# An attention pipeline between two recurrences: weight loads moved ahead in the DMA queue, and VectorE's integration chain reordered

### What is the reference?

```python
def _derivative(q, p, drive, coupling, bias):
    dq = q - q ** 3 / 3.0 - p + drive + jnp.tanh(q) @ coupling.T + bias
    dp = EPSILON * (q + ALPHA - BETA * p)
    return (dq, dp)

def _rk4_step(q, p, drive, coupling, bias):          # DT = 0.01, CLAMP = 20
    dq1, dp1 = _derivative(q, p, ...)
    dq2, dp2 = _derivative(q + 0.5 * DT * dq1, p + 0.5 * DT * dp1, ...)
    dq3, dp3 = _derivative(q + 0.5 * DT * dq2, p + 0.5 * DT * dp2, ...)
    dq4, dp4 = _derivative(q + DT * dq3, p + DT * dp3, ...)
    q_next = q + DT / 6.0 * (dq1 + 2 * dq2 + 2 * dq3 + dq4)
    p_next = p + DT / 6.0 * (dp1 + 2 * dp2 + 2 * dp3 + dp4)
    return jnp.clip(q_next, -CLAMP, CLAMP), jnp.clip(p_next, -CLAMP, CLAMP)

# x = x + attention(oscillator trace of x), weights w_q, w_k, w_v, w_o
# x = x + ffn(GRU(x))
```

### What was edited?

In the queue's loop turn the load of wo moves from the front to the end, behind the load of wbuf and the stores of V. On VectorE, the clamp of the state in stage 0 comes before the first sum; the clamp of the slow variable p moves from the end of stage 3 to behind the next argument. The sum S2 is no longer made by two additions on GpSimd but by one multiply-add on VectorE, in stage 2, and the row late and the sum S3 are formed in stage 2 as well, around the base row of the argument. In stage 3 the row Y comes first and the cubic term behind W. The tile S12 goes.

```diff
             for G in range(last_head):
                 g, par, j = G % NH, G % 2, by_block(G)
                 cols = slice(TW * j, TW * j + TW)
-                if G >= 2:
-                    sp.wait_ge(out_mm, G - 1)
-                sp.dma_start(m.wo[par][:], a["wo"][:, g, :]).then_inc(wo_loaded[par], 16)
                 if G + 2 < last_head:
                     nxt = (G + 2) % NH
                     sp.wait_ge(v_mm, G + 1)
...
                 for b in range(B):
                     sp.dma_start(m.V[at:at + TW, g, TW * j // P, b, :], m.vrow[par][TW * b:TW * b + TW, :]
                                  ).then_inc(v_in[par], 16)
+
+                if G >= 2:
+                    sp.wait_ge(out_mm, G - 1)
+                sp.dma_start(m.wo[par][:], a["wo"][:, g, :]).then_inc(wo_loaded[par], 16)
@@ GpSimd
                     tt(m.S1[:], m.U[:, 1, 0:3:2, :], now[:, STATE:5:3, :], ALU.subtract).then_inc(sums, 1)
-                    pool.wait_ge(sums, 5 * u + 3)
-                    pool.wait_ge(v_ready, 4 * u + 3)
-                    tt(m.S12[:], m.S1[:], m.U[:, 2, 0:3:2, :], ALU.add).then_inc(sums, 1)
-                    pool.wait_ge(sums, 5 * u + 4)
-                    tt(m.S2[:], m.S12[:], m.U[:, 2, 0:3:2, :], ALU.add).then_inc(sums, 1)
@@ VectorE, stage 0
+                if u and u <= T:
+                    dve.wait_ge(v_ready, 4 * u + 1)
+                    ts(now[:, STATE, :], U[:, 0, 0, :], CLAMP, -CLAMP, ALU.min, ALU.max).then_inc(state_ready, 1)
                 if fhn:
                     if u:
                         after(slow)
                     w0 = step(fma(m.W[:], both(now[:, SLOW, :]), -DT / 2 * PSCALE, now[:, DRIVE:5:4, :]))
-                if u and u <= T:
-                    dve.wait_ge(v_ready, 4 * u + 1)
-                    ts(now[:, STATE, :], U[:, 0, 0, :], CLAMP, -CLAMP, ALU.min, ALU.max).then_inc(state_ready, 1)
@@ VectorE, stage 2
                     t2 = cubic(Us[:, 0, :], t1)
-                    after(t2, w)
-                    base = step(fma(U[:, 3, 1:3, :], m.t2[:], DT, m.W[:]))
                 if fhn or u == T:
                     dve.wait_ge(rest_done, u + 1)
                     late = step(fma(m.late[par][:, i, 0, :], rest, DT / 6, m.drive_6[par][:, i, :]))
+                if fhn:
+                    dve.wait_ge(sums, 3 * u + 3)
+                    s2 = step(fma(m.S2[:], Us, 2.0, m.S1[:]))
+                    after(t2, w)
+                    base = step(fma(U[:, 3, 1:3, :], m.t2[:], DT, m.W[:]))
+                    after(s2, late)
+                    late = step(fma(m.S3[:], m.S2[:], THIRD, m.late[par][:, i, :, :]))
@@ VectorE, stage 3
                     after(late)
-                    dve.wait_ge(sums, 5 * u + 5)
-                    s3 = step(fma(m.S3[:], m.S2[:], THIRD, m.late[par][:, i, :, :]))
+                    y = step(fma(m.Y[:], both(Us[:, 1, :]), -DT / 6 * PSCALE, m.S3[:]))
...
                     t1 = square(Us[:, 0, :])
-                    after(s3)
-                    y = step(fma(m.Y[:], both(Us[:, 1, :]), -DT / 6 * PSCALE, m.S3[:]))
-                    t2 = cubic(Us[:, 0, :], t1)
                     after(y)
                     w = step(fma(m.W[:], Us, THIRD_REST, m.Y[:]))
+                    t2 = cubic(Us[:, 0, :], t1)
...
-                if fhn and u + 1 < T:
-                    after(base)
-                    par, i = ring(u + 1)
-                    slow = step(ts(m.ring[par][:, i, SLOW, :], m.NX[:, 1, :], (CLAMP - PSHIFT) / PSCALE, (-CLAMP - PSHIFT) / PSCALE,
-                                   ALU.min, ALU.max))
@@ VectorE, after stage 3
                 if u < T:
                     after(base)
                     argument(U[:, 0, 0, :], DT / 6, m.NX[:, 0, :], 4 * u + 3)
+                    if u + 1 < T:
+                        par, i = ring(u + 1)
+                        slow = step(ts(m.ring[par][:, i, SLOW, :], m.NX[:, 1, :], (CLAMP - PSHIFT) / PSCALE, (-CLAMP - PSHIFT) / PSCALE,
+                                       ALU.min, ALU.max))
```

More of the change, by code:

```diff
@@ L85, in allocate_pipeline @@
     m.left, m.left2, m.rest16 = sb("left", [P, 4, S8]), sb("left2", [P, 2, S8]), sb("rest16", [P, S8], BF16)
-    m.left3, m.S12 = sb("left3", [P, S8]), sb("S12", [P, 2, S8])
+    m.left3 = sb("left3", [P, S8])
     m.t1, m.t1z = sb("t1", [P, 2, S8]), sb("t1z", [P, 2, S8])
@@ L542, in _ @@
                     tt(now[:, SUM0, :], now[:, DRIVE, :], now[:, STATE, :], ALU.add).then_inc(sums, 1)
-                    pool.wait_ge(sums, 5 * u + 1)
+                    pool.wait_ge(sums, 3 * u + 1)
                     tt(now[:, SUM1, :], now[:, SUM0, :], now[:, DRIVE, :], ALU.add).then_inc(sums, 1)
@@ L659, in stage0 @@
                 now = m.ring[par][:, i, :, :] if u <= T else None
-                base = zc = 0
+                base = 0
                 if done:
@@ L667, in stage0 @@
                     w0 = step(fma(m.W[:], both(now[:, SLOW, :]), -DT / 2 * PSCALE, now[:, DRIVE:5:4, :]))
-                if u and u <= T:
-                    dve.wait_ge(v_ready, 4 * u + 1)
-                    ts(now[:, STATE, :], U[:, 0, 0, :], CLAMP, -CLAMP, ALU.min, ALU.max).then_inc(state_ready, 1)
-                if fhn:
                     t1 = step(stt(out=m.t1z[:, 0, :], in0=U[:, 0, 0, :], scalar=-1.0 / 3.0, in1=U[:, 0, 0, :], op0=ALU.mult, op1=ALU.mult))
@@ L697, in stage1 @@
                     t1 = square(Us[:, 0, :])
-                    dve.wait_ge(sums, 5 * u + 1)
+                    dve.wait_ge(sums, 3 * u + 1)
                     w = step(fma(m.W[:], both(Us[:, 1, :]), -DT / 2 * PSCALE, m.ring[par][:, i, SUM0:5:2, :]))
@@ L718, in stage2 @@
                     t1 = square(Us[:, 0, :])
-                    dve.wait_ge(sums, 5 * u + 2)
+                    dve.wait_ge(sums, 3 * u + 2)
                     w = step(fma(m.W[:], both(Us[:, 1, :]), -DT * PSCALE, m.ring[par][:, i, SUM1:5, :]))
                     t2 = cubic(Us[:, 0, :], t1)
-                    after(t2, w)
-                    base = step(fma(U[:, 3, 1:3, :], m.t2[:], DT, m.W[:]))
                 if fhn or u == T:
@@ L735, in stage3 @@
                 par, i = ring(u)
-                base = a2 = slow = 0
+                base = a2 = 0
                 if fhn:
@@ L764, in stage3 @@
                     a2 = step(stt(out=m.a2[:], in0=m.gate[:, 1, :], scalar=1.0, in1=m.gate[:, 2, :], op0=ALU.subtract, op1=ALU.mult))
-                if fhn and u + 1 < T:
-                    after(base)
-                    par, i = ring(u + 1)
-                    slow = step(ts(m.ring[par][:, i, SLOW, :], m.NX[:, 1, :], (CLAMP - PSHIFT) / PSCALE, (-CLAMP - PSHIFT) / PSCALE,
-                                   ALU.min, ALU.max))
-                return base, a2, slow
+                return base, a2
             drives(0)
@@ L794, in _ @@
                     argument(U[:, 3, 0, :], DT, U[:, 3, 1, :], 4 * u + 2)
-                base, a2, slow = stage3(u, v, late, rn)
+                base, a2 = stage3(u, v, late, rn)
                 attention(4 * u + 3)
```

### What does the profiler show before the change?

How to read it: one execution, slowest core, us unless ns; L and a number is a source line. 1 busy time by engine, 2 the same in 40 slices (tenths; PEclk the granted TensorE clock), 3 DMA queues, 4 the chain that set the end, 5 groups by cost and what they waited for, 6 DMA issues and landing times. The chain is left out here.

```text
span 2096.0 us, 67139 instructions
## 1 busy us (share of the span) xinstructions
PE 1588.7 (76%) x22706; PEld 1294.7 (62%) x22706; DVE 1188.9 (57%) x9218; ACT 713.2 (34%) x3852; POOL 562.6 (27%) x2385
## 2 busy tenths in 40 slices
PE   2347777788878787887888888888877877769890
PEld 1236666677767676676767666676766667735550
DVE  7986666676667667765666566666521223453333
ACT  2333333444444344443333343343322222121230
POOL 4443333333333333322332232233200000014005
PEclk9997555887878888887778787777777776569995
DMA  4001211111112112111111111111111110022683
GB/s 155 1 10 36 57 47 49 57 52 55 50 56 58 48 48 59 50 45 48 48 47 48 47 48 47 48 47 48 48 46 47 46 47 9 3 79 72 209 248 109
DMA packets 86382, 124.33 MB, mean 59 GB/s; under 512 B 16608, under 2 KB 59424, under 8 KB 85408
## 3 DMA queue, kind: packets, MB, share of 16 engines
q1 hardware_dynamic: 82976, 111.74, 17.8%
q0 software_dynamic: 3072, 8.39, 1.3%
HBM read 98.05 MB, written 13.63 MB: 53 GB/s over the span
## 5 line engine op out<-in xcount | busy, mean ns | idle before, releaser
L508 ACT ACTIVATE T<-U 128x8 f16<-128x8 f32 x1024 | 214.1, 209 | 677.3 <-DVE U L577 676.8
L264 PE MATMUL bank<-T,C_hi 128*128 128x4 f16 (+1 forms) x4096 | 287.0, 180 | 134.9 <-ACT T L508 132.6
L264 PEld LDWEIGHTS bank<-T,C_hi 128*128 128x128 f16 x4096 | 222.7, 108 | 226.9 <-ACT T L508 164.3
L277 PE MATMUL bank<-h_hi,Whh_lo 128*128 128x64 f16 (+1 forms) x3072 | 301.9, 206 | 23.5 <-DVE h_hi L663 23.5
L277 PE MATMUL bank<-h_hi,Whh_hi 128*128 128x64 f16 (+1 forms) x3072 | 305.6, 208 | 0.0
L294 PE MATMUL bank<-qT,wbuf 128*128 128x128 f32 x512 | 112.8, 354 | 227.7 <-DMA wbuf<-in_wqkv 222.0
L277 PEld LDWEIGHTS bank<-h_hi,Whh_lo 128*128 128x128 bf16 x3072 | 247.2, 110 | 28.9 <-DVE h_hi L663 28.1
L277 PEld LDWEIGHTS bank<-h_hi,Whh_hi 128*128 128x128 f16 x3072 | 252.4, 110 | 1.4
L294 PEld LDWEIGHTS bank<-qT,wbuf 128*128 128x128 f32 x512 | 83.4, 232 | 241.1 <-DMA wbuf<-in_wqkv 234.8
L277 PE MATMUL bank<-h_lo,Whh_hi 128*128 128x64 bf16 (+1 forms) x3072 | 205.2, 207 | 1.8 <-DVE h_lo L687 1.7
L577 DVE SCALAR_TENSOR_TENSOR U<-bank,pair 128x8 f32<-128x8 f32 x256 | 41.9, 164 | 288.6 <-PE bank L264 287.7
(11 more groups left out here) (199 smaller groups left out, 3741.2 us busy)
## 6 DMA issues: line engine op xcount, KB each, us to landing
wbuf<-in_wqkv SPq DMA_DIRECT2D x128, 384.0 KB, 3.4
wo<-in_wo SPq DMA_DIRECT2D x128, 128.0 KB, 2.2
wgu<-in_wgu SPq DMA_DIRECT2D x32, 352.0 KB, 4.0
V<-vrow SPq DMA_DIRECT2D x512, 16.0 KB, 2.3
wdn<-in_wdn SPq DMA_DIRECT2D x32, 176.0 KB
x_exchange<-V SPq DMA_DIRECT2D x4, 1024.0 KB, 13.4
xe<-x_exchange SPq DMA_DIRECT2D x32, 128.0 KB, 2.8
y_exchange<-y SPq DMA_DIRECT2D x32, 128.0 KB, 3.7
```

What stands on the lines that cost most here:

```text
L264: last = mm(copies[:, :, B * mo:B * mo + B], w[:, k, P * mo:P * mo + P], x[:, B * k:B * k + B].unsqueeze(1).broadcast_to((P, r, B)), start ...
L277: last = mm(copies[:, :, at + B * mo:at + B * mo + B], w[:, k, D * g + P * mo:D * g + P * mo + P], x[:, B * k:B * k + B].unsqueeze(1).broa ...
L508: f(m.T16[u % 2][:, SLOT[s], :], m.U[:, s, 0, :], ACT.Tanh).then_inc(t16_ready, 1)
```

### How long did it take before?

| | |
|---|---|
| Time, median of 3 runs | 2088.56 us (2085.63 to 2091.11) |
| Profiled execution, its time | 2097.69 us |
| Profiled execution, span | 2096.0 us |
| PE busy | 1588.7 us (76%) |
| PEld busy | 1294.7 us (62%) |
| DVE busy | 1188.9 us (57%) |
| ACT busy | 713.2 us (34%) |
| POOL busy | 562.6 us (27%) |
| Mean granted TensorE clock | 0.784 |

### What was predicted before the run?

It took TensorE's waits for late weights and V, caused by queue order, as the bound: 2088.6 - 261.5 = 1827 us, less 77 us for the clock, about 1750 us, range 1630 to 1850 us.

### Faster or slower?

New time over old: 0.7495, so faster.

The kernel after took 1567.84 us (median of 4 runs, 1553.19 to 1574.82) against 2089.84 us of the kernel before on the same chip: ratio 0.7495, 95% interval 0.744 to 0.7551.

A forecast was written before the change was run, and what follows sets the result against it.

The forecast's parts named there:

- The waits go whole: TensorE's waits in the heads for wbuf, 222.0 us, and before the products with V, 39.5 us, come off almost whole: 261.5 us.
- The clock term: TensorE's half-clock stretches after stops partly go: at most 309 us over 91 heads, a quarter counted, 77 us.
- VectorE as next limit: In the heads, VectorE, 0.97 busy at full clock, becomes the next limit, so only a quarter of 309 us counts.
- The reordering on VectorE is small: Stage 2's added 0.26 us stays hidden; stages 3 and 0 lose about 0.3 us of chain, showing only in 33 steps.
- 10 us for the first 33 steps: The shorter chain of stages 3 and 0 shows only in the first 33 steps, some 10 us, within the sum's error.
- The way to the other side: Longer stage 2 exposed in all 256 steps (67 us), waits moved to ScalarE or VectorE, lower clock: about 2110 us; slower 0.02.

### Why the prediction of 1750 us was wrong

**The main cause.** One DMA queue issued the weights of the next attention head (wbuf) and the stores of V behind a wait for an output product that neither needs. TensorE therefore stopped for 1.9 us on average in 117 of the 128 heads, and most stops were followed by 3 to 7 us at clock 0.50 in place of 1.00. With the queue's order alone changed the kernel took 0.7495 of its time, the same ratio as with the whole change. Of the 516 us by which the attention stretch shortened, 251 were idle time of TensorE and 265 were the same products done at the full clock.

**The waits go whole: right.** The prediction took off 222.0 us of waits for wbuf and 39.5 us in front of the products with V, 261.5 us in all. Both are gone from the trace of the kernel after, and over the heads, from the first query product to the last, TensorE's idle time fell from 301.8 to 51.0 us. Both parts of the move were needed: with wbuf alone moved and the stores of V left behind wo, the wait in front of the products with V grew to 212.1 us and the kernel took 1943.75 us.

**The clock term: the step that failed.** The prediction read from one stop that the clock halves some 1 us after TensorE resumes, for about 6.8 us, put the most that could come back at 309 us (3.4 us, half of 6.8, in each of 91 heads), and then counted a quarter of it, 77 us, because VectorE was 0.97 busy in a microsecond at full clock and should become the next limit. That quarter is the term that was too small: 265 us came back, in TensorE's busy time for the same products. The one stop was not typical either: over all the heads the trace has 107 pieces at half clock, 723 us together; 26 began during a stop, and 36 lasted half as long, 3.4 us. With the measured term the sum would have been 2088.6 - 261.5 - 265 = 1562 us, against 1567.84 measured. Three runs show the term by itself. With weights late as before but the wait filled by extra products, the clock was 0.98 over the heads and the useful products took 999.8 us in place of 1274.22. With weights early and a stop of 2.4 us put into each head, the time was 2130.43 us and the clock over the heads 0.77, as in the kernel before: 300 us of stops and 274 us of clock. With stops of 1.2 us the kernel took 1814.09 us, 136.5 of them stops and 118 the clock's.

**VectorE as next limit: wrong.** One busy microsecond was taken for a limit. In the kernel after, 150 us with both recurrences and the heads (from and to, length, busy time of PE, PEld, DVE, ACT and POOL in us, granted clock, DMA share, GB/s):

```profile
850.00:1000.00 150.00, 148.02 (x3133) 125.96 (x3133) 137.20 (x1264) 88.58 (x514) 50.56 (x245) 1.00 0.25 71
```

TensorE is busy 148.02 of 150 us and VectorE 137.20. VectorE is close, but its busy time over the heads (897 us) stays under TensorE's 1009, so TensorE still set the pace; and with VectorE's work in its old order the time was the same. VectorE's sum over the heads before, 928.72 us in 1576, would have told that it was no reason for the quarter: it is a floor of about 930 us, while the predicted 1750 us leave 1576 - 261.5 - 77 = 1237 us for the heads.

**The estimate that was at hand.** The mean clock of 0.77 over the 1576 us of the heads in the kernel before means about 725 us at clock 0.50 ((1 - 0.77) / 0.5 x 1576). Had everything taken twice as long there, half of that time, 362 us, would come back at full clock; that is an estimate from these two numbers. 265 us were measured from before to after, and 274 with the wait filled. The doubling is not what the trace shows: from 1.00 to 0.50 the four value products went from 0.69 to 1.20 us, 1.74 times as long, the starts of products of 64 columns from 31 to 53 ns apart, 1.7 times, and those of 4 columns from 26 to 27 ns. How much of the missing time each of these accounts for is open. The estimate, 97 us too high, is still nearer than the quarter, which was 188 us too low. The same halving is in the prediction's 3.4 us a head.

**The reordering on VectorE is small: right.** With that part alone the ratio was 0.9995 (0.9961 to 1.0029). The prediction's 10 us for the first 33 steps, ahead of the first head, were 6: the first query product starts at 140.5 us in place of 146.4, at 140.0 with the reordering alone and at 147.0 with the queue's order alone. That gain does not show in the whole time, whose runs spread over 22 us.

**The way to the other side: did not happen.** It had the longer stage 2 exposed in all steps and the clock falling further under steadier load, for 2110 us. The clock rose with steadier load, to 1.00, and no new wait for ScalarE or VectorE of any size appeared (41.3 us in all over the heads, where the kernel before had 36.8).

### What carries over to other kernels?

When TensorE's clock falls after its stops, a stop costs twice: price it as its own length plus what the products that follow lose at the lower clock, here about 2 us plus about 2 us per head. Cut the second term down for another engine only if that engine's summed busy time over the stretch is longer than the time that the sum leaves for it; here 265 us came back of the 362 that are half of the time at clock 0.50. In a queue that issues in program order, look at what each issue waits for and ask whether the issues behind it need that event; a load that waits for nobody must not stand behind one that does, and the stores behind it have to move along with it. A cheap test of the clock term is to fill the wait with products that nobody reads: if the kernel gets faster from more work, as here from 2073.45 to 1890.89 us, the clock is the cause.

### What did the runs show of the hardware that was not expected?

- Short stops brought the half clock. Put into each head of the kernel after, whose TensorE is otherwise 0.95 busy there, stops of 1.2 us took the mean clock over the heads from 1.00 down to 0.87, and stops of 2.4 us to 0.77. Not every short stop did it: 128 of them gave 61 pieces at half clock. Nor is the delay fixed. With stops of 2.4 us one stop had the clock at 1.00 and was followed by 0.50 about 1 us after it, and in the next the clock fell while TensorE still stood (from and to, length, busy time of PE, PEld, DVE, ACT and POOL in us, granted clock, DMA share, GB/s):

```profile
903.00:904.00 1.00, 0.00 (x0) 0.00 (x0) 0.10 (x2) 0.00 (x0) 0.63 (x7) 1.00 0.08 20
904.00:905.00 1.00, 0.68 (x4) 0.68 (x4) 0.00 (x0) 0.00 (x0) 0.66 (x4) 0.80 0.00 0
905.00:906.00 1.00, 1.00 (x15) 0.39 (x14) 0.00 (x0) 0.37 (x1) 0.00 (x0) 0.50 0.07 16
...
914.00:915.00 1.00, 0.00 (x0) 0.00 (x0) 0.70 (x8) 0.41 (x3) 0.65 (x7) 0.92 0.34 90
915.00:916.00 1.00, 0.08 (x1) 0.08 (x1) 0.00 (x0) 0.00 (x0) 0.63 (x7) 0.50 0.09 19
```

- The busier stretch had the lower clock. In the kernel after, from 20 to 100 us, TensorE is busy a third of the time, with stops under 1 us but for two of 1.6 and 5.15 us, and the clock is 1.00 throughout; from 1200 to 1305 us, where only the GRU runs, it is busy four fifths of the time at 0.61. Same columns, and ahead of them the product behind the longest stop (start, us, then the idle time before it):

```profile
43.63 0.27 PE L265 MATMUL bank<-T,C_hi 128*128 128x4 f16 x4 [5.15 <-ACT T L509]
...
20.00:100.00 80.00, 26.67 (x500) 19.80 (x500) 73.93 (x582) 25.70 (x168) 29.37 (x146) 1.00 0.05 20
...
1200.00:1305.00 105.00, 83.90 (x1819) 76.01 (x1815) 44.63 (x302) 24.28 (x114) 0.76 (x4) 0.61 0.04 9
```

  No run here was made to explain this pair; it stays open.
